# Rows of maxima sent two chunks earlier, and one ScalarE wait taken out, in a one-core macaron layer

**Profile.** How to read it: one execution, slowest core, us unless ns; L and a number is a source line. 1 busy time by engine, 2 the same in 40 slices (tenths; PEclk the granted TensorE clock), 3 DMA queues, 4 the chain that set the end, 5 groups by cost and what they waited for, 6 DMA issues and landing times.

```text
span 2003.5 us, 62109 instructions
## 1 busy us (share of the span) xinstructions
PE 1915.5 (96%) x24312; PEld 1316.7 (66%) x24312; DVE 1654.8 (83%) x3630; ACT 1374.5 (69%) x2778; POOL 313.0 (16%) x736
## 2 busy tenths in 40 slices
PE   4999999799999999999999999999999999999999
PEld 3777776565656666565666656566565666669998
DVE  7655566598989999898999989999898999847663
ACT  5322221487878888787888878888787888884444
POOL 3100000011111111110111111111111101124444
PEclk9999999898989999999999999999999999999999
DMA  6111221211111111111111111111111111101110
GB/s 195 50 51 50 76 75 50 69 42 48 44 46 44 43 42 45 47 43 49 44 43 42 46 45 43 50 43 42 43 46 42 42 52 33 57 28 64 57 50 22
DMA packets 82836, 102.40 MB, mean 51 GB/s; under 512 B 16752, under 2 KB 45168, under 8 KB 82544
## 3 DMA queue, kind: packets, MB, share of 16 engines
q1 hardware_dynamic: 81920, 98.03, 17.2%
q10 hardware_dynamic: 624, 0.40, 0.1%
HBM read 68.46 MB, written 29.36 MB: 49 GB/s over the span
## 4 chain that ended last, share of the span: by engine, by line
PE 86%; DVE 4%; SPq 4%; DMA 3%; issue 1%; ACT 1%; POOL 0%; POOLq 0%; ACTq 0%; DVEq 0%
PE PS L1364 29%; PE PS L1348 28%; PE PS L1238 9%; PE PS L1215 7%; PE PS L1185 6%; PE PS L1412 4%; DMA QT<-MT 2%; SPq L474 2%; PE PS L1293 1%; PE PS L1151 1%; PE PS L1209 1%; DVE BNS L833 1%; DVE OA L886 1%; SPq L462 1%; DMA PG<-w_exp_t 1%
## 5 line engine op out<-in xcount | busy, mean ns | idle before, releaser
L777 ACT ACTIVATE PG<-PS 128x512 f32<-128x512 f32 (+3 forms) x2304 | 1137.0, 562 | 222.9 <-PE PS L1348 192.8
L1018 DVE TENSOR_REDUCE MXP<-PS 128x1 f32<-128x512 f32 x1792 | 1091.8, 678 | 80.8 <-PE PS L1238 80.4
L1238 PE MATMUL PS<-KT,QT 48*128 48x512 f32 (+3 forms) x2304 | 783.4, 439 | 2.9 <-DVE MXP L1018 2.3
L1348 PE MATMUL PS<-QT,KT 50*128 50x512 f32 (+3 forms) x2304 | 745.3, 430 | 41.3 <-DMA QT<-MT 34.8
L1364 PE MATMUL PS<-PG,VH 128*17 128x128 f32 x16896 | 666.1, 279 | 0.0
L1364 PEld LDWEIGHTS PS<-PG,VH 128*17 128x17 f32 x16896 | 438.7, 98 | 213.9 <-issue 190.8
L1348 PEld LDWEIGHTS PS<-QT,KT 50*128 50x128 f32 x2304 | 369.0, 189 | 316.0 <-ACT PG L777 197.7
L1238 PEld LDWEIGHTS PS<-KT,QT 48*128 48x128 f32 x2304 | 373.9, 189 | 34.5 <-issue 14.6
L610 POOL TENSOR_SCALAR_AFFINE_SELECT PG<-PG 128x128 f32<-128x128 f32 x512 | 145.3, 292 | 1030.5 <-ACT PG L777 1021.8
L1014 DVE CUSTOM_DVE_ANT_0 PS<-PS,MASK 128x128 f32<-128x128 f32 (+3 forms) x512 | 241.3, 510 | 41.0 <-PE PS L1238 40.2
L703 ACT ACTIVATE PG<-PS,GB 128x512 f32<-128x512 f32 x128 | 90.2, 705 | 170.6 <-PE PS L1185 170.6
(11 more groups left out here) (110 smaller groups left out, 1194.3 us busy)
## 6 DMA issues: line engine op xcount, KB each, us to landing
QT<-q_parts SPq DMA_DIRECT2D x256, 64.0 KB
KT<-k_parts SPq DMA_DIRECT2D x256, 64.0 KB
q_parts<-OA SPq DMA_DIRECT2D x16, 512.0 KB, 2.8
QT<-q_parts SPq DMA_DIRECT2D x256, 32.0 KB
k_parts<-OA SPq DMA_DIRECT2D x16, 512.0 KB, 5.1
KT<-k_parts SPq DMA_DIRECT2D x256, 32.0 KB
o_parts<-OS SPq DMA_DIRECT2D x128, 64.0 KB
OA<-o_parts SPq DMA_DIRECT2D x32, 256.0 KB
```

What stands on the lines that cost most here:

```text
L777: nc.scalar.activation(PB[u % P_BUFFERS][:, q0:TILE], bank(u % S_BANKS)[:, q0:TILE], ACT.Exp, scale=1.0 / DH ** 0.5).then_inc(exp_done, 1)
L1018: nc.vector.tensor_reduce(dst, bank(b), AX.X, ALU.max).then_inc(mx_red, 1)
L1238: mm(bank(4 + qs % 2 if b is None else b, w), q[0:SC, (BT * place(j) + qs) * P:(BT * place(j) + qs + 1) * P].bitcast(f32r), k[0:SC, c * TI ...
L1348: mm(bank(u % S_BANKS)[:, q0:TILE], kt[0:SM, kb * P:(kb + 1) * P].bitcast(f32r), qt[0:SM, place(j) * TILE + q0:(place(j) + 1) * TILE].bitc ...
```

**Old kernel.**

| what | value |
| --- | --- |
| time, median of 3 (lowest to highest) | 2011.85 us (2010.71 to 2019.79) |
| the profiled execution's own time | 2005.29 us |
| its span | 2003.5 us |
| TensorE busy | 1915.5 us, 96% |
| VectorE busy | 1654.8 us, 83% |
| ScalarE busy | 1374.5 us, 69% |
| TensorE's mean granted clock | 0.976 of full speed |
| share of TensorE in the chain that ended last | 86% |

**Task.**

```python
x = x + 0.5 * ffn(layernorm(x))
a = layernorm(x)
scores = einsum('bhqk,bhkd...', Q, K) / sqrt(16)      # Q, K, V from a; causal mask
probs = softmax(scores)
x = x + einsum('bhsv,hdv->bsd', probs @ V, WO)
x = x + 0.5 * ffn(layernorm(x))
# ffn: y = x @ W_exp + b; butterfly of 10 stages; gelu; butterfly; @ W_con + b
```

**Change tried.** It moves the point in SyncE's loop at which `load_m` for a group is called two chunks forward, and drops ScalarE's waits for three of the stores of split rows (`parts_out`) ahead of the first exponential. The rest of the diff deletes code that belongs to the set `COPIED`, which is empty: `copied(u)` is False for every unit, and `RED_N[u]` is equal to the expression that replaces it, so no instruction comes from those lines.

```diff
@@ SyncE
             def split_slot(i):
-                return (split_group(i) + 2) * GROUP // BT
+                return (split_group(i) + 2) * GROUP // BT - 2
 ...
             for s in range(-AHEAD, H * NCH + 3):
                 for i in range(1, 2 * H):
                     if split_slot(i) == s - 1:
                         load_m(i)
@@ ScalarE
-            for w in range(1, 4):
-                act.wait_ge(parts_out[w], 16 * (NT + 1))
-
             def exponential(u):
```

More of the change, by code:

```diff
@@ L59 @@
 VALUES_BEHIND = 3
-FINAL_BEHIND = 3
 S_BANKS = 3
 P_BUFFERS = 8
-C_BUFFERS = 6
-FOLD_WIDTHS = (256, 128)
-FOLD_STEPS = 3 * len(FOLD_WIDTHS) - 1
 K_FIRST = {c: min(n for n, (_, a) in enumerate(CH) if a == c) for c in range(NT)}
@@ L78 @@
 SLICE = 2 * 16
-COPIED = frozenset(())
 WO_AT, XT_AT = (24, 25, 26, 28), 37
@@ L192, in wide @@
             return oa[:, i * DK * TILE:(i + 1) * DK * TILE].rearrange("p (k t) -> p k t", k=DK)
-        COPY = [oa[:, 5 * DK * TILE + i * TILE:5 * DK * TILE + (i + 1) * TILE] for i in range(C_BUFFERS)]
         OT, SUMS, XT2B = [wide(i) for i in range(2)], [wide(2 + i) for i in range(2)], wide(4)
@@ L245, in program @@
         st_ps, exp_done, masked, pv_done = sem("st_ps"), sem("exp_done"), sem("masked"), sem("pv_done")
-        mx_copied, fold_step, mx_folded = sem("mx_copied"), sem("fold_step"), sem("mx_folded")
         vh_rdy = [sem(f"vh_rdy{t}") for t in range(NT)]
@@ L382, in max_item @@
             return u + MX_AHEAD
[L384 to L400, removed]
         def split_items(i):
@@ L611, in mask @@
                                             pattern=[[1, P]], channel_multiplier=-1).then_inc(masked, 1)
[L613 to L630, removed]
             def copies_v_in(g):
@@ L644, in _ @@
                     mask(u)
-                for u in items_in(g):
-                    if copied(u):
-                        fold(u)
                 copies_v_in(g)
@@ L778, in exponential @@
                                      ACT.Exp, scale=1.0 / DH ** 0.5).then_inc(exp_done, 1)
[L780 to L786, removed]
             def take_sums(u):
@@ L798, in _ @@
                     exponential(u)
-                for u in items_in(g):
-                    if copied(u):
-                        copy_maxima(u)
                 for u in VALUES_IN[g]:
@@ L961, in split_step @@
                 if k == 0:
-                    ready = max(RED_N[u] for u in split_items(i)) if i else MX_AHEAD + FREE_MX
+                    ready = split_items(i)[-1] + 1 + MX_AHEAD + FREE_MX if i else MX_AHEAD + FREE_MX
                     dve.wait_ge(mx_red, ready)
@@ L1077, in _ @@
             nc.vector.memset(O_SUM, 0.0).then_inc(att_init, 1)
[L1079 to L1084, removed]
             for g in range(GROUP_N):
-                for u in finals_in(g):
-                    final_maximum(u)
                 steps = splits_in(g)
                 for u in group_units(g):
-                    if u < MX_UNITS and not copied(u):
+                    if u < MX_UNITS:
                         _, n, _, _, qs = unit(max_item(u))
@@ L1247, in bank_free @@
                     pe.wait_ge(v_ev, NT * BT + FREE_V)
-                elif before >= 0 and copied(before):
-                    pe.wait_ge(mx_copied, COPY_N[before] + 1)
                 elif before >= 0:
-                    pe.wait_ge(mx_red, RED_N[before])
+                    pe.wait_ge(mx_red, max_item(before) + 1 + FREE_MX)
             transposes(XN, xn_rdy, seq_f(0), seq_f(0))
```

**Predicted.** TensorE was taken to bound the attention; 35 us of stops, 20 of clock and 6 of ScalarE wait sum to 61 us, taken as 58 because of VectorE, giving 1954 us, range 1937 to 1976.

**Outcome.** Faster: a run takes 3.7% less time than it did.

| | before | after |
| --- | --- | --- |
| time, median of 4 (lowest to highest) | 2011.89 us (2010.71 to 2019.79) | 1939.15 us (1938.41 to 1939.77) |
| the profiled execution's own time | 2005.29 us | 1939.33 us |
| its span | 2003.5 us | 1937.5 us |
| TensorE busy | 1915.5 us | 1892.1 us |
| span less TensorE busy | 88.0 us | 45.4 us |

The ratio after to before is 0.963, 95% interval 0.9605 to 0.9655: faster, by 72.7 us between the medians and by 66.0 us between the two traces.

A forecast was written before the change was run, and what follows sets the result against it.

The forecast's parts named there:

- the 15 waits for the maxima: TensorE's stops at changes of head, 34.8 us in all; the earlier send was to end them at nearly every change.
- The pushed-back loads: Key and query loads behind SyncE's earlier send; claimed to serve chunks of the next head further on and have room.
- the strongest way to a slower kernel: SyncE stands at the send, loads come late, TensorE waits 1.2 us more per head: near 2030 us; slower 0.02.
- The clock behind the stops: Matmuls slowed around changes of head: about 4.1 us beyond the stop, charged in full at five of fifteen, 20 us.
- the 6 us: TensorE's 6.3 us wait for ScalarE's first exponential; removing the wait for unneeded stores was to give most back.
- the 3 for VectorE: VectorE, 9.98 of 10 us busy at full speed, was to hold back a little: 61 us taken as 58.

**Why the prediction had the direction and the mechanism, and where it came out short.**

The main cause of the gain is that TensorE no longer stops for the row maxima at the 15 changes of head, and so keeps its full clock there: of the 66 us between the two traces, 35 are stops in the heads that are gone, 23 are TensorE's work in the heads done in less busy time, and 8 are the start of the attention. With the earlier send alone, and the ScalarE wait left in, the kernel took 1946.53 us against 2016.17 us for the kernel before, run beside it; the whole change took 1939.15 against 2011.89. The forecast was 1954 us, a gain of 58, in a range of 1937 to 1976; the gain came out at 72.7.

- **The stops go entirely.** It said that the 15 waits for the maxima, 34.8 us in all, end because the maxima would land some 2 us before they are wanted. In the trace after, the send follows the transpose within 0.03 us, the transfers are issued by 455.45 us and the tile is wanted at 459.68, so 4.2 us later, where TensorE had started 1.85 us after the last issue before; no wait of this kind is left. This step held. When the send of the group that the next head needs first was moved two chunks later instead, the stops grew to 103.2 us and the time to 2089.78, so it is the stop itself and not the company in SyncE's queue that sets the time.
- **The pushed-back loads have room.** It said that the key and query loads behind the send are not needed soon. TensorE has no wait for them in the trace after; the strongest way to a slower kernel, that TensorE would stand for these loads instead, did not come about.
- **The clock behind the stops was sized too small.** This is the step that failed. It charged five of the fifteen changes with a full fall of 4.1 us, 20 us in all. In the trace before, the clock was below full behind 11 of the 15 stops, and TensorE's busy time over the heads fell by 1342.6 − 1319.4 = 23.2 us with the change, about 2.1 us for each fall. The fall that was priced, at 0.68 of the clock over the 16 us behind the first stop, is the deepest of all. So the price was about twice the mean and the number less than half of what it was; that the two errors nearly cancelled is luck. The trace had all fifteen changes to count.
- **The median execution lost more clock than the profiled one.** The sum was worked out from a trace of 2005.29 us and taken off a median of 2011.85. Of 13 executions of the kernel before on one chip the fastest took 2002.46 us at a mean clock of 0.981 and the slowest 2026.49 at 0.966; the four of the changed kernel lie within 1.4 us, at 0.995 and 0.996. So the change also takes away a loss that varies from run to run, some 6.7 us of the 72.7 here (72.7 − 66.0), the largest part of what the forecast missed. The spread goes with the stops: with the earlier send and the ScalarE wait left in, four executions lay within 2.8 us; with the send as before and that wait out, ten lay within 21 us, at clocks of 0.968 to 0.980. That the slower ones have more or deeper falls behind the same stops is what this suggests; no trace of so slow an execution shows it stop by stop.
- **VectorE did not hold anything back.** It took 3 us off because VectorE was busy for 9.98 of 10 us at full speed. Over the heads it is busy for 1273.57 of 1320 us after, TensorE for 1319.39, and TensorE's only wait for a row maximum is the same single 2.3 us as before.
- **The start gave the 6 us and 2 more.** It took TensorE's one wait for ScalarE's first exponential, 6.3 us. The stretch to about 448 matmuls of the attention shrank from 38 to 30 us: the wait, and busy time that fell from 31.66 to 29.72 us, as the clock had been at half right behind the wait. With the ScalarE wait alone taken out, the kernel was 9.3 us faster by its ratio of 0.9954 (interval 0.9922 to 0.9986); with the wait left in and the send early, the span was 7.3 us longer than that of the whole change.

The parts add up in the two traces: start 8 us and heads 58; the spans differ by 66.0. Against the forecast of 58 that is 3 us more for the clock in the heads, 2 more at the start and the 3 for VectorE that were not lost.

The Trainium skill, page "TensorE: Matmul & The Clock Gate", section "Part 1: The HAM clock gate", says that the activity monitor grants one of two levels, 1.2 and 2.4 GHz, by how busy TensorE has been recently. The traces agree: behind the first change of head 24 value matmuls took 1.42 us, and 0.78 a little later; the six microseconds behind the first stop of the attention read 0.50, and the heads without stops read 1.00. The same section says that how many slow matmuls a kernel starts with varies from run to run, as the chip's observation does not start with the kernel. The 13 executions at mean clocks of 0.966 to 0.981 would fit the same cause for the falls inside the kernel, which no run here shows.

**What to carry to other kernels.**

Where the engine that sets the time stops for a short transfer at every turn of an outer loop, look for where the transfer stands in its issuing engine's program order: here its data lay ready for 4.7 us behind loads that nobody was waiting for yet. Price such a stop by the matmuls that are missing in the stretch behind it, at every turn, and not by its idle time alone: here 34.8 us of stops in the heads took some 58 us. Such a count is on the high side: over the 16 us behind each of the fifteen stops 487 of 15 × 263 matmuls are missing, which is 30 us at 263 in 16 us, where the busy time lost in the heads was 23. And when stops and clock are what is taken away, take the gain off the median of several executions, since the one that was profiled may have lost less clock than most: here it was 6.6 us faster than the median.

**What the runs showed of the hardware.**

Whether the clock falls behind a stop of 1 to 3 us isn't told by the stop's length. With the ScalarE wait out and the send as before, these were the two shortest of the 15 stops (the last number is the idle time), and only behind the shorter one was the clock below full:

```profile
1429.40 0.46 PE L1276 MATMUL PS<-QT,KT 50*128 50x512 f32 x1 [2.00 <-DMA QT<-MT]
...
1691.62 0.75 PE L1276 MATMUL PS<-QT,KT 50*128 50x512 f32 x1 [1.60 <-DMA QT<-MT]
```

The 16 us behind them:

```profile
1429.40:1445.40 16.00, 16.00 (x263) 10.42 (x264) 15.45 (x31) 13.90 (x30) 2.25 (x9) 1.00 0.15 37
1691.62:1707.62 16.00, 16.00 (x212) 9.80 (x216) 12.84 (x23) 11.24 (x23) 1.54 (x6) 0.79 0.11 25
```

With the send of group 0 two chunks later the stops were 6.2 to 7.9 us, and behind all 15 of 15 the clock was below full, to a mean of 0.65 to 0.83 over 16 us; behind those of 1.0 to 2.9 us in the kernel before it was 11 of 15, to 0.68 to 0.89. So behind the longer stops the clock was low every time, while TensorE's busy time per stop, over that of the changed kernel, rose only from (1915.5 − 1892.1) / 15 = 1.6 us to (1934.4 − 1892.1) / 15 = 2.8 us, against stops three times as long (the small share of the start is in both figures).

A fall can also come after the stop. In the kernel before, the clock was full throughout the first stop and for the first 1.13 us behind it; it was at half from 471 to 480 us, while TensorE was busy without a gap:

```profile
466.69:468.87 2.18, 0.00 (x0) 0.03 (x1) 0.81 (x2) 0.42 (x1) 0.00 (x0) 1.00 0.09 21
468.87:470.00 1.13, 1.13 (x14) 0.74 (x18) 0.59 (x1) 0.57 (x2) 0.00 (x0) 1.00 0.28 65
471.00:480.00 9.00, 9.00 (x80) 5.10 (x80) 5.96 (x10) 4.56 (x10) 0.81 (x4) 0.50 0.08 25
```
